# Cross-attention pass two: both subtractions of a step ahead of both sums on VectorE

## What was changed

`cross_lo` is cut in two at the end of the subtraction; the remainder becomes `cross_sum`. A step now calls `cross_lo` for both pairs and then `cross_sum` for both. No operation, tile or semaphore count changes.

```diff
@@ -1356,6 +1356,10 @@
                     if j:
                         dve.wait_ge(den_last, s.number(-1))
                 tt(PLR[:, k, :, :], bank[:], PHR[:, k, :, :], ALU.subtract).then_inc(pl_done, 1)
+
+            def cross_sum(s, j):
+
+                bank = SP[s.bank(j)]
                 acc = DA[:, s.h % 2]
                 if j and shared(s.c):
                     return
@@ -1395,6 +1399,8 @@
                     invert_cross(s.h - 1)
                 for j in range(2):
                     cross_lo(s, j)
+                for j in range(2):
+                    cross_sum(s, j)
                 if s.h and s.is_chunk(1):
                     take_out(s.h - 1)
                 if s.h and s.is_chunk(16):
```

## The program it belongs to

```python
q1 = split_heads(x1 @ Wq1, N1)                      # 512 rows, 8 heads of 64
k = jnp.concatenate([k1, k2], axis=1)               # 512 + 8192 rows
v = jnp.concatenate([v1, v2], axis=1)
sim = jnp.einsum('bihd,bjhd->bhij', q1, k) * scale
attn = jax.nn.softmax(sim, axis=-1)
out = jnp.einsum('bhij,bjhd->bihd', attn, v)
return out.reshape(B, N1, h * d) @ Wo + bo
```

## The kernel as it stood

| | before |
|---|---|
| median of 3 | 1703.21 us (1702.41 to 1708.3) |
| profiled execution | 1697.71 us, span 1695.9 us |
| TensorE matmul busy | 1645.4 us (97%) |
| VectorE busy | 1257.7 us (74%) |
| ScalarE busy | 911.8 us (54%) |
| GpSimd busy | 731.5 us (43%) |
| mean granted TensorE clock | 0.973 |

### Profiler output for the unedited kernel

One profiled execution on the slowest core, in us unless ns is written; L12 is line 12 of the kernel. 1 busy time (PEld: TensorE's weight loads), 2 busy tenths in 40 slices (PEclk: granted clock), 3 DMA queues, 4 the chain that ended last, 5 costly groups with the idle time before them and its releaser, 6 DMA issues.

```text
span 1695.9 us, 24198 instructions
## 1 busy us (share of the span) xinstructions
PE 1645.4 (97%) x6924; PEld 1162.7 (69%) x6924; DVE 1257.7 (74%) x1385; ACT 911.8 (54%) x1126; POOL 731.5 (43%) x502
## 2 busy tenths in 40 slices
PE   7999999999998999999999999997999999999998
PEld 4777777777755777777777777665557778558686
DVE  4888888888876999999999999637776631387312
ACT  5222222222214999999999999525444443346332
POOL 3111111111102888988889888600161224431242
PEclk8999999999997999999999999999998999998999
DMA  5777777777663565555554555100032032120121
GB/s 198 190 184 189 184 190 182 190 183 191 158 187 93 168 195 181 170 180 172 179 192 159 171 176 163 61 4 0 31 121 69 28 118 79 59 75 1 37 94 44
DMA packets 162661, 222.36 MB, mean 131 GB/s; under 512 B 14560, under 2 KB 84576, under 8 KB 161824
## 3 DMA queue, kind: packets, MB, share of 16 engines
q1 hardware_dynamic: 162592, 221.48, 44.7%
HBM read 144.74 MB, written 72.35 MB: 128 GB/s over the span
## 4 chain that ended last, share of the span: by engine, by line
PE 89%; DVE 6%; ACT 3%; issue 2%; DVEq 0%; POOL 0%; ACTq 0%; POOLq 0%
PE banks L557 24%; PE banks L635 8%; PE banks L977 7%; PE banks L622 7%; PE banks L636 7%; PE banks L623 7%; PE banks L578 5%; PE banks L958 3%; PE banks L692 3%; PE banks L819 3%; PE banks L528 1%; PE banks L838 1%; PE banks L521 1%; PE banks L544 1%; PE banks L868 1%
## 5 line engine op out<-in xcount | busy, mean ns | idle before, releaser
L1326 DVE TENSOR_REDUCE cross_max<-banks 128x1024 f32 (+1 forms) x272 | 323.3, 1221 | 73.9 <-PE banks L578 73.8
L1358 DVE TENSOR_TENSOR p_lo_ring<-banks,probs_hi_lo 128x1024 fp32r<-128x1024 f32 x272 | 332.1, 1221 | 24.3 <-ACT banks L1068 23.4
L1067 ACT ACTIVATE probs_hi_lo<-banks 128x1024 fp32r<-128x1024 f32 x272 | 279.3, 1027 | 24.2 <-PE banks L623 13.7
L1068 ACT ACTIVATE banks<-banks 128x1024 f32<-128x1024 f32 x272 | 278.0, 1022 | 0.0
L1649 POOL TENSOR_TENSOR ctx_lo<-probs,ctx_hi 128x512 fp32r<-128x512 f32 x64 | 82.4, 1291 | 348.3 <-ACT ctx_hi L998 348.3
L635 PE MATMUL banks<-probs_hi_lo,v_ring 128*128 128x512 f32 x544 | 226.8, 417 | 4.2 <-DVE p_lo_ring L1358 4.2
L1680 POOL TENSOR_TENSOR den_last<-den_last,p_lo_ring 128x512 f32<-128x512 f32 (+1 forms) x128 | 210.0, 1641 | 42.2 <-DVE p_lo_ring L1358 35.6
L622 PE MATMUL banks<-q_hi_twice,k_ring 128*128 128x512 f32 x544 | 225.4, 414 | 1.6 <-issue 1.6
L623 PE MATMUL banks<-q_lo_shift,k_one_ring 65*128 65x512 f32 x544 | 217.7, 400 | 0.0
L1677 POOL TENSOR_TENSOR den_last<-den_last,probs_hi_lo 128x512 f32<-128x512 f32 (+1 forms) x128 | 210.2, 1642 | 14.8 <-ACT probs_hi_lo L1067 5.8
L636 PE MATMUL banks<-p_lo_ring,v_ring 128*128 128x512 f32 x544 | 214.6, 395 | 0.0
(11 more groups left out here) (241 smaller groups left out, 2930.8 us busy)
## 6 DMA issues: line engine op xcount, KB each, us to landing
k_kept<-probs_hi_lo SPq DMA_DIRECT2D x272, 128.0 KB, 2.3
v_kept<-out_acc SPq DMA_DIRECT2D x68, 512.0 KB, 3.4
k_ring<-k_kept SPq DMA_DIRECT2D x136, 256.0 KB, 2.9
v_ring<-v_kept SPq DMA_DIRECT2D x136, 256.0 KB, 2.7
k_one_ring<-k_kept SPq DMA_DIRECT2D x136, 128.0 KB, 3.2
ffn_ring<-wffn SPq DMA_DIRECT2D x22, 768.0 KB, 4.4
probs<-ctx_t SPq DMA_DIRECT2D x64, 256.0 KB, 4.3
w_qkv_then_out<-wqkv SPq DMA_DIRECT2D x2, 3072.0 KB, 10.1
```

The lines of the kernel that those rows point to most:

```text
L1067: nc.scalar.activation(PHR[:, k, :, :], bank[:], ACT.Exp, scale=SCALE_A).then_inc(e_hi, 1)
L1068: nc.scalar.activation(bank[:], bank[:], ACT.Exp, scale=SCALE_A).then_inc(e_done, 1)
L1326: nc.vector.tensor_reduce(CMX[:, 2 * p:2 * p + 2, qt, at].rearrange("p h c -> p (h c)"), SP[maxima_bank(j)][:], AX_X, ALU.max).then_inc(ap ...
L1358: tt(PLR[:, k, :, :], bank[:], PHR[:, k, :, :], ALU.subtract).then_inc(pl_done, 1)
```

## Forecast, written ahead of the run

The prediction took a loop through the first pair's bank release to bound pass two: 96 steps of 5.7 us and 40 of 6.1 make 791 us, 241 above 550, so about 1945 us, range 1900 to 1995.

## Timing with the edit

The edit cost 15.1% of the run time.

| | before | after |
|---|---|---|
| median | 1703.03 us (1702.41 to 1708.3, 4 runs) | 1964.11 us (1959.28 to 1966.38, 4 runs) |
| ratio, 95% interval | | 1.1515 [1.1494, 1.1536] |
| profiled execution, span | 1697.71, 1695.9 us | 1959.28, 1957.5 us |
| TensorE busy | 1645.4 us (97%) | 1738.5 us (89%) |
| VectorE busy | 1257.7 us (74%) | 1273.9 us (65%) |

The kernel became 15% slower. VectorE, ScalarE and GpSimd run the same instructions at the same mean durations and wait more; VectorE's busy time is 16 us higher because its instructions overlap less in the records. From the start of ScalarE's rounded exponential of one step's second pair to that of the next, the trace has a mean of 4.04 us before and 5.93 us after (135 intervals each, worked out from the starts). Times 136 steps the difference is 257 of the 261 us, so all but some 4 us was lost inside pass two.

A forecast was written before the change was run, and what follows sets the result against it.

The forecast's parts named there:

- main cause: Pass two: first pair's sum, moved behind the second subtraction, closes a loop between steps; 5.7 us per step, not 4.04.
- The ring's terms: Pass two's loop: 1.98 us to the subtraction, 1.14 to the sum, sum 1.21, scores 1.26, ScalarE's start about 0.1.
- GpSimd in shared chunks: 40 steps behind heads' first chunks: two 2.41 us additions behind the exponential delay the next step's second exponential; 6.1 us.
- The clock: TensorE, idle 2 us of each step, could get its lower clock, doubling the loop's scores: about 2060 us.
- strongest case against itself: Pass two: VectorE trails ScalarE, the sum comes only 1.14 us later, three banks hold that; 1703 us; within 0.5%: 0.03.

## Review

### Why the prediction was right in its main cause, and wrong in one term

The change has VectorE take both pairs' subtractions of a step ahead of both sums; 1945 us was forecast in a range of 1900 to 1995, and 1964 us came, from 1703 us.

**The main cause, as forecast.** A step of pass two works on two pairs of key tiles. VectorE's sum of the first pair into the softmax denominator frees the PSUM bank that TensorE needs for the second pair of the next step. Behind the second subtraction it has to wait for the second pair's full exponential, so scores, exponential, second subtraction and first sum form a ring that every step passes through once. In the changed kernel VectorE waits for that exponential ahead of each of the 136 second subtractions, 1.79 us on average. The ring measures 5.78 us in the profile of the changed kernel against a step of 4.04 us before: 136 steps times 1.74 us is 237 of the 261 us lost. With the first pair's sum read from SBUF, and the bank so freed at the subtraction, the kernel took 1792.91 us in the changed order and 1793.11 us in the old one: without the ring the order costs nothing that shows. That both lie above 1703 us is put down to the sum and GpSimd's additions, which hold each other up in SBUF (told below); no run tests that on its own. With the ring made 0.7 us longer in two thirds of its turns the kernel took 2043 us; inside the hardware loop the usual such turn went from 5.78 to 6.50 us, and the others stayed.

**The ring's terms.** Forecast from the trace of before were 1.98 us from the rounded exponential to the subtraction, 1.14 to the sum's start, 1.21 for the sum, 1.26 to the end of the scores and an estimated 0.1 to ScalarE, 5.7 in all. In the changed kernel they were 2.07, 1.14, 1.21, 1.27 and 0.09, 5.78 in all. The 0.08 us that the sum lacked, nearly all of it in the two exponentials with their handover, make 11 us over 136 steps.

**The step that failed: GpSimd in shared chunks.** In a shared chunk, every third, GpSimd sums the whole second pair in two long additions, but for the heads' first chunk. The forecast gave the 40 steps behind such chunks 6.1 us in place of 5.7, because these additions were taken to hold back ScalarE's second pair of the very next step. That adds 16 us which do not exist. The semaphore's count had been misread by one, and the description of the kernel before has the same error: `act.wait_ge(den_last, s.number(-1))` waits for the additions of the step before the last. The trace of before showed it already: ScalarE began the second pair behind a shared step before GpSimd had even begun that step's second addition:

```profile
907.04 1.03 ACT L1067 ACTIVATE probs_hi_lo<-banks 128x1024 fp32r<-128x1024 f32 x1
...
907.23 2.42 POOL L1680 TENSOR_TENSOR den_last<-den_last,p_lo_ring 128x1024 f32<-128x1024 f32 x1
```

The timeline of the changed kernel shows the same at a shared chunk:

```profile
914.48 2.39 POOL L1686 TENSOR_TENSOR den_last<-den_last,p_lo_ring 128x1024 f32<-128x1024 f32 x1
...
916.63 1.03 ACT L1067 ACTIVATE probs_hi_lo<-banks 128x1024 fp32r<-128x1024 f32 x1 [0.53 <-PE banks L623]
```

GpSimd's addition ends at 916.87, and ScalarE began the next step's second pair at 916.63, released by TensorE's scores. The size was about right, 6.03 us from the start of that step's exponential (910.84) to the end of the additions; that the next step waits for it was wrong. The usual steps behind shared chunks take 5.6 to 5.9 us, none of them 6.1.

**The clock: forecast as all or nothing, came in part.** The forecast named the lower TensorE clock as a case of its own, at about 2060 us, and left it out of the sum. In fact the granted clock went back and forth: 0.92 and 0.88 in two windows of 100 us where it had been 1.00, with up to 2.0 us at a time between TensorE's matmuls in which it waited for the bank. The Trainium skill, "TensorE: Matmul & The Clock Gate", section "A second HAM failure mode: psum-queue depth-cycling", tells of a kernel whose TensorE pauses briefly between groups of matmuls as it goes through its PSUM banks, and whose clock swings between the two levels; the trace agrees. It costs little here, because the lower level only hurts where it falls on the four scores in the ring: 30 of 135 steps were over 0.1 us longer than usual, by 20 us in all, and in 29 of them it did. Filling TensorE's idle time with six unused matmuls in 82 of the 136 steps put the clock at 0.97 and took the kernel to 1955.69 us. None of the filled steps was longer than usual by that much, and 250 us of the loss stayed, so the clock is not the main cause.

**How the sum came out.** The error for GpSimd (16 us too much) and the two omissions (the clock 20 us, the ring's 0.08 us 11 us) largely cancel: 1945 - 16 + 20 + 11 = 1960, with 1964 measured. That the forecast came within 19 us is partly luck. Without the error for GpSimd it would have been 1929 us, 35 below the measured time; the range, 50 us wide above the forecast, had room for that too.

**The ways to the other side.** The forecast's strongest case against itself was that VectorE trails ScalarE so far that the second exponential is already done when the first subtraction ends, so that three banks absorb a short delay and the time stays at 1703 us. It did not come true: VectorE waited for the second exponential in every step, and the delay does not pass once through the banks but comes back each step.

### What to carry to other kernels

When the order on an in-order engine changes, follow each release that moved, not the engine's busy time: ask whose next work it frees, and whether the way from there leads back to the work that the release now stands behind. If it does, and the ring's length divided by the steps it spans is longer than the step of before, that is the new step, and idle time elsewhere follows from it. Read a semaphore's count in whole steps, and look in the trace whether the wait is there, before it goes into a sum.

### What the runs showed of the hardware

Taking the first pair's sum from SBUF in place of PSUM was to cost nothing, and the kernels that did so took 87 us more than the kernel before, in both orders. With both operands in SBUF the sum of 128x1024 fp32 took 1.21 us at the least, but 2.15 us in a case where GpSimd was adding when it began, and a GpSimd addition of 1.28 us then took 2.13 us. In the changed order with the sum from SBUF, 84 sums began more than 0.2 us before the end of a GpSimd operation that was under way; 83 of them ended 1.08 or 1.09 us behind it, and the one left, which began within 0.01 us of GpSimd's, took 1.22 us. The Trainium skill, "SBUF — State Buffer", section "SBUF: two separate sides", says that a VectorE instruction with two SBUF inputs and a GpSimd instruction that reads SBUF exclude each other for the whole instruction; the trace agrees but for some 0.1 us of overlap, as each of the two ended about 1.1 us after the one before it. With one operand in a PSUM bank, in the kernel before, the same sum took 1.20 to 1.22 us all 128 times, beside a busy GpSimd too. So the bank that this kernel holds for the sum also keeps VectorE out of GpSimd's way.
